# Graph network kernel: edge terms one group ahead in the gather stage, place one-hots after them, three places for the counting one-hots

## What was changed

TensorE makes the edge terms of group g+1 right after the row sums of group g, ahead of the counting work of group g. VectorE builds the place one-hots of group g+1 after the edge-term reductions of group g instead of before them. The counting one-hots get three places instead of two.

```diff
+HOTS = 3
...
-        c_hot = VQ[:, 2 * TILES:2 * TILES + 2 * GROUP * SLOTS].bitcast(BF16) \
-            .rearrange("p (s k n j) -> p s k n j", s=2, k=2, j=GROUP)
+        c_hot = VQ[:, 2 * TILES:2 * TILES + HOTS * GROUP * SLOTS].bitcast(BF16) \
+            .rearrange("p (s k n j) -> p s k n j", s=HOTS, k=2, j=GROUP)
...
             def first_layer(fixed):
                 zero_acc()
+                if fixed:
+                    wide_terms(0)
                 for g in range(GROUPS_IN):
                     if fixed:
-                        sum_fixed(g, wide_terms(g))
+                        sum_fixed(g)
+                        if g + 1 < GROUPS_IN:
+                            wide_terms(g + 1)
...
-                if k >= 2:
-                    dve.wait_ge(s_cnt, k - 1)
+                if k >= HOTS:
+                    dve.wait_ge(s_cnt, k - HOTS + 1)
...
             def fixed_group(g):
...
-                if g == 0:
-                    place_hots(0)
                 dve.wait_ge(s_rown, g + 1)
                 if g >= 2:
                     dve.wait_ge(s_used, 2 * (g - 1))
                 link(dve.tensor_tensor(rest, rows, ring_h[:, g % RING, 0:n, :], ALU.subtract))
                 dve.tensor_tensor(low, rest, parts_h[:, g % 2, 0, 0:n, :], ALU.subtract).then_inc(s_w, 2)
-                if g + 1 < GROUPS_IN:
-                    place_hots(g + 1)
...
                 edge_hots(1)
+                if weights_of is fixed_group:
+                    place_hots(0)
                 for g in range(GROUPS_IN):
                     weights_of(g)
                     if g + 2 < GROUPS_IN:
                         edge_hots(g + 2)
                     adapt_of(g)
+                    if weights_of is fixed_group and g + 1 < GROUPS_IN:
+                        place_hots(g + 1)
```

More of the change, by code:

```diff
@@ L1366, in cell_count @@
                 for j, t in enumerate(ts):
-                    mm = pe.matmul(bank(5, SLOTS, SLOTS), c_hot[:, k % 2, 1, :, j], c_hot[:, k % 2, 0, :, j],
+                    mm = pe.matmul(bank(5, SLOTS, SLOTS), c_hot[:, k % HOTS, 1, :, j], c_hot[:, k % HOTS, 0, :, j],
                                    start=(t == 0), stop=(t == TILES_IN - 1))
@@ L1400, in wide_terms, with sum_fixed @@
             def wide_terms(g):
[L1401 to L1420, removed]
+                pe.wait_ge(s_ohe, g + 1)
+                if g >= 1:
+                    pe.wait_ge(s_ejr, g)
+                if g == SWITCH:
+                    pe.wait_ge(s_kept, KEPT)
+                    pe.matmul(bank(4, BANK), zeros_b[:, 0:P], zeros_b[:, :], start=True, stop=False,
+                              skip_group_check=True)
+                for j, T in enumerate(tiles_of(g)):
+                    to = bank(7, EJ_W, at=j * EJ_W) if j < HEAD else bank(terms_bank(g), EJ_W, at=(j - HEAD) * EJ_W)
+                    for h in range(WIDE[T]):
+                        at = (FROM[T] + h) * EJ_W
+                        mm = pe.matmul(to, ohT_e[:, g % 2, h, j * P:(j + 1) * P], ej_p[:, at:at + EJ_W],
+                                       start=(h == 0), stop=(h == WIDE[T] - 1), skip_group_check=True)
+                mm.then_inc(s_ej, 1)
+            def sum_fixed(g):
                 pe.wait_ge(s_w, 2 * g + 2)
@@ L2301, in cell_hots @@
                 n, t = len(ts), ts[0]
-                if k >= 2:
-                    dve.wait_ge(s_cnt, k - 1)
+                if k >= HOTS:
+                    dve.wait_ge(s_cnt, k - HOTS + 1)
                 for i, of in enumerate((bucket, dst_b)):
-                    last = dve.tensor_tensor(c_hot[:, k % 2, i, :, 0:n],
+                    last = dve.tensor_tensor(c_hot[:, k % HOTS, i, :, 0:n],
                                              of[:, t:t + n][:, None, :].to_broadcast([P, SLOTS, n]),
```

## The program it belongs to

```python
# layer 0: gather a row per edge, scale it, sum by destination
h1 = jax.nn.relu(jnp.einsum('ni,rij->nrj', inputs, weight1) + bias1)
h2 = jnp.einsum('nrj,rjo->nro', h1, weight2)
msg = h2[src, rel_type] * norm
agg = jax.ops.segment_sum(msg, dst, num_segments=inputs.shape[0])
...
# layer 3: a term per edge, made from the embeddings of both ends
ei = emb[atom_z[src]]
ej = emb[atom_z[dst]]
adapt_logit = jnp.sum(ei * (ej @ adaptW.T), axis=-1, keepdims=True)
mj = node_mult[dst]
```

## Where the time went without the edit

| | before |
|---|---|
| median of 3 runs | 6429.44 us (6424.48 to 6429.62) |
| the profiled execution, its own time | 6417.15 us |
| its span | 6415.2 us |
| TensorE busy | 3780.4 us (59%) |
| VectorE busy | 4238.8 us (66%) |
| ScalarE busy | 2628.3 us (41%) |
| GpSimd busy | 4016.8 us (63%) |
| mean granted clock | 0.612 |

### Its profile

How to read it: one execution, slowest core, us unless ns; L and a number is a source line. 1 busy time by engine, 2 the same in 40 slices (tenths; PEclk the granted TensorE clock), 3 DMA queues, 4 the chain that set the end, 5 groups by cost and what they waited for, 6 DMA issues and landing times.

```text
span 6415.2 us, 114267 instructions
## 1 busy us (share of the span) xinstructions
PE 3780.4 (59%) x42464; PEld 2911.5 (45%) x42467; DVE 4238.8 (66%) x7618; ACT 2628.3 (41%) x5527; POOL 4016.8 (63%) x4023
## 2 busy tenths in 40 slices
PE   8244444544555445436666666666666666898885
PEld 7144444322222222214444444444444445887775
DVE  5555544666666666716666666666676677888999
ACT  2111111111111111224555555555555555788886
POOL 3766666666666666665555565565566565436996
PEclk7555555555555555555555566555555556999998
DMA  4555422222222222123333333333333334687775
GB/s 163 178 158 173 121 47 47 49 56 49 49 49 51 49 48 49 39 37 56 61 58 60 62 61 63 62 63 59 62 65 63 60 63 73 191 230 198 213 212 141
DMA packets 1135477, 575.83 MB, mean 90 GB/s; under 512 B 752611, under 2 KB 1074543, under 8 KB 1134785
## 3 DMA queue, kind: packets, MB, share of 16 engines
q1 hardware_dynamic: 1030017, 457.40, 29.8%
q0 software_dynamic: 104896, 110.96, 7.9%
HBM read 399.84 MB, written 168.16 MB: 89 GB/s over the span
## 4 chain that ended last, share of the span: by engine, by line
another core or an unknown queue 22%; DVE 19%; PE 17%; issue 16%; ACT 12%; POOL 10%; SPq 3%; DMA 1%; DVEq 0%; ACTq 0%; POOLq 0%
PE ps L1653 4%; ACT rb L1805 3%; DVE ps L2340 3%; PE ps L1425 2%; POOL meta_b L1203 2%; POOL meta_b L1200 2%; PE ps L1367 2%; ACT meta_a L1735 2%; PE ps L1467 2%; ACT at_table L1850 2%; ACT rb L1850 2%; POOL ring L1065 1%; DVE meta_a L2430 1%; DVE row_src L2503 1%
## 5 line engine op out<-in xcount | busy, mean ns | idle before, releaser
L1077 POOL DMA_INDIRECT by_src<-meta_a,row_src x1612 | 1628.1, 1010 | 1089.8 <-issue 452.5
L1065 POOL DMA_INDIRECT ring<-h_table,meta_b x1616 | 1651.9, 1022 | 856.9 <-issue 446.6
L1720 ACT ACTIVATE ring<-ring,meta_b 128x48 f32<-128x48 f32 x1616 | 386.2, 322 | 2093.8 <-DMA ring<-h_table,meta_b 2065.1
L1425 PE MATMUL ps<-ring,WX 128*128 128x48 bf16 x2188 | 420.7, 236 | 709.1 <-DVE row_src L2504 528.7
L1467 PE MATMUL ps<-meta_a,w1T 40*48 40x256 f32 x806 | 401.6, 593 | 541.6 <-DMA meta_a<-in_attrT 217.0
L1425 PEld LDWEIGHTS ps<-ring,WX 128*128 128x128 bf16 x2188 | 364.2, 166 | 739.0 <-DVE row_src L2504 552.8
L2870 DVE TENSOR_TENSOR meta_b<-big,ps 128x1152 bf16<-128x1152 bf16 (+1 forms) x546 | 698.8, 1280 | 0.0
L1607 PE MATMUL ps<-dst_i,meta_b 128*128 128x128 bf16 x2450 | 367.2, 291 | 424.0 <-ACT at_table L1850 174.9
L1559 PE MATMUL ps<-WX,meta_b 128*128 128x49 bf16 (+1 forms) x14742 | 580.2, 199 | 36.2 <-issue 32.3
L1559 PEld LDWEIGHTS ps<-WX,meta_b 128*128 128x128 fp8e4 (+1 forms) x14742 | 564.9, 107 | 39.9 <-issue 35.5
L1425 PE MATMUL ps<-row_src,WX 128*128 128x48 bf16 x4376 | 449.1, 233 | 114.3 <-issue 113.6
(11 more groups left out here) (396 smaller groups left out, 9482.2 us busy)
## 6 DMA issues: line engine op xcount, KB each, us to landing
by_src<-default SPq DMA_DIRECT2D x44, 1456.0 KB
meta_a<-by_src SPq DMA_DIRECT2D x229, 234.0 KB, 3.8
rb<-lo_rows SPq DMA_DIRECT2D x202, 256.0 KB
rb<-src_rows SPq DMA_DIRECT2D x273, 144.0 KB
rb<-dst_rows SPq DMA_DIRECT2D x273, 144.0 KB
meta_a<-in_attrT SPq DMA_DIRECT2D x402, 80.0 KB
ring<-h_table,meta_b POOLq DMA_INDIRECT x1616
by_src<-meta_a,row_src POOLq DMA_INDIRECT x1612
```

The costliest lines, as they stand in the source:

```text
L1065: pool.indirect_dma_start(ring[:, gg % RING, j, 0:width], None, table, bass.IndirectOffsetOnAxis(ap=index(g * GROUP + j), axis=0)) \
L1077: pool.indirect_dma_start(by_src, bass.IndirectOffsetOnAxis(ap=row_src[:, t:t + 1], axis=0), rec[:, q % RECS, j, :], None).then_inc(s_sc[q ...
L1425: mm = pe.matmul(acc_of(FROM[T] + h, FEAT), hot_w[:, g % 2, h, :, j], rows, start=False, stop=False, skip_group_check=True)
L1720: scaled = act.activation(row, row, ACT.Copy, scale=meta_b[:, t, M_NORM:M_NORM + 1])
```

## Expected

GpSimd was taken to set the gather stage's length, idling partly for ring places. VectorE's order -30, third place -20 and TensorE's order +15 summed to -35 us, so 6394 us, range 6335 to 6440 us.

## Timing with the edit

The edit saved 0.78% of the run time.

| | before | after |
|---|---|---|
| median, same comparison | 6422.31 us (10 runs) | 6370.40 us (6362.25 to 6384.36, 10 runs) |
| ratio | | 0.9922 (95% interval 0.9909 to 0.9935) |
| the profiled execution, its own time | 6417.15 us | 6383.57 us |
| its span | 6415.2 us | 6381.7 us |
| VectorE busy | 4238.8 us | 4229.0 us |

The change makes the kernel 52 us, 0.8%, faster. The last two rows are taken from GpSimd's timeline. The two profiles differ by 33.5 us; 29.4 us of that lie in the cell groups and 3.8 us in the step groups.

What follows compares the result with a forecast made beforehand.

Steps and rivals of the forecast that it cites:

- half of 61 us: Gather stage: 47 ring-place waits, each ended 1.3 us sooner, give 61 us at most; half, 30 us, was counted.
- a sixth of 132 us: VectorE's waits at the counting one-hots (L2305), 69.2 + 62.6 us: about a sixth, 20 us, was to reach GpSimd.
- What bounds the stage: Gather stage: GpSimd sets its length, busy 1651.9 us and idle 856.9 us, of which 446.6 us is untouched issue gap.
- VectorE's order, counted at 30 us: Place one-hots leave the front of the edge-term reduction, so a ring place comes free 1.3 us sooner: 30 us gained.
- TensorE's order, counted as 15 us lost: Edge terms ahead of the counting matmuls bring VectorE's counting scans their sums 1.2 us later: about 15 us lost.
- The third place, counted at 20 us by itself: A third place for the counting one-hots goes at VectorE's waits at L2305: 20 us gained.
- The way to the other side: VectorE late in most counting groups, 1.2 us new waiting in about 60: +70 us, near 6465 us; slower by over 0.2%: 0.20.

## Review

### Why the prediction was right, and one step of it wrong

**Outcome.** The forecast was 6394 us, 35 us faster; measured were 6370.4 us, 52 us faster. Direction and range held; the size was under by a third. That it came so near is in part luck: the parts were guesses (half of 61 us, a sixth of 132 us), one of them had the wrong sign, and one gives nothing by itself.

**What bounds the stage: right.** GpSimd gathers rows into a ring of four places, and its idle time beyond the gap between gathers is waiting for a place. The main cause of the measured gain is that these waits shrank from some 394 us (201.2 unnamed, 175.5 for VectorE's reduction, 17.1 for TensorE's sums) to some 355 us (208.7, 52.4 and 93.5 us). The unnamed waits were nearly all for TensorE's row sums too (199 of 201.2 us), so more than half of this waiting was for TensorE from the start, which the prediction's sum leaves out. The gain has two parts: VectorE's new order, and TensorE's new order together with the third place.

**VectorE's order, counted at 30 us: right.** The place one-hots, 1.1 us a group, no longer stand in front of the reduction that frees a ring place. With this alone the kernel was 0.43% faster, 27 us (interval 0.25 to 0.61%), and the wait for the reduction was 87.3 us, against 175.5 us in the kernel before. (The two profiles come from comparisons in which the kernel before differs by 1%; of two kernels compared side by side, the one with this order waited 29.1 us for the reduction from group 78 on, the one without it 60.8 us.) Added to the third place it brought 34 us, added to the third place and TensorE's order 37 us (0.9979 to 0.9922 of 6430 us). The size of the term held; that half of the 61 us would reach the time had no row behind it. This is half or more of the gain.

**TensorE's order, counted as 15 us lost: wrong.** The step that failed is "The edge-term matmuls were never late, so doing them earlier gains nothing". They were late in groups 8 to 77. On TensorE they stood behind the counting matmuls of the group before, and VectorE's destination one-hots waited for them: 153 us in these groups. The view of waits from 680 to 3400 us, of which the prediction used four rows, had this one too:

```profile
DVE WX L2398 <- remote: 158.4, 33, 11.1
```

The order made a circle. TensorE waited for the counting one-hots of a group (159.8 us in groups 8 to 77), made its edge terms only after counting with them, and VectorE waited for those edge terms before it built the next counting one-hots. With TensorE's new order and the third place TensorE's wait for the counting one-hots is 8.0 us (VectorE's old order) or 16.2 us (the whole change); it is 89 to 160 us in the four profiles beside them that lack one of the two or both. With the third place and VectorE's old order, making the edge terms early up to group 77 turned a ratio of 1.0000 (0.9988 to 1.0011) into 0.9947 (0.9929 to 0.9966), which is the clearest proof that it gains. Added to VectorE's order and the third place, TensorE's order brought 16 us more (0.9947 to 0.9922, the intervals overlap a little), in the profiles 27 us gained in groups 8 to 77 and 7 us lost from group 78 on. The edge terms are still not early: VectorE waits 326 us at the destination one-hots there with the whole change, and 408 us with TensorE's order alone put back. The prediction shows no row for its reading; the matmuls' recorded ends would bear it out, but they say little here, as the last section shows. The cost that was feared is real, but by the profiles it sits where counting steps and scans run: without VectorE's new order the groups from 78 on became 23 us longer (1501.5 to 1524.5 us), and using TensorE's order only up to group 77 turned a ratio of 0.9979 into 0.9947. With VectorE's new order beside it the cost was 7 us; a likely reason, only argued, is that the place one-hots now run while TensorE makes the scans' inputs.

**The third place, counted at 20 us by itself: right in size only beside TensorE's order.** Alone it gave nothing (1.0000, 0.9988 to 1.0011), and with VectorE's order nothing clear (0.9957 without it, 0.9947 with it). With three places VectorE passed the counting one-hots, where it had waited 219 us in groups 8 to 77, and waited as long for edge terms and row sums, which TensorE makes in an order of its own. With the two orders already in place the third brought 24 us (0.9959 to 0.9922), and in the profiles these groups became 28 us shorter (873.7 to 846.0 us). With two places and both new orders, VectorE stood 338 us at the counting one-hots (234.8 + 103.2). VectorE met TensorE at two points of one group, each point late by itself; taking away one handed its wait to the other. Six profiles agree: groups 8 to 77 took 873 to 878 us without TensorE's order or without the third place, and 846 to 847 us with both. GpSimd's wait for the reduction in these groups was 83.5 us before, 79.5 us with the third place alone, 62.6 us with both orders and two places, and 4.6 us with everything; its wait for the row sums rose in return, by name from 3.8 to 48.5 us. TensorE's pauses for which the profile names no wait were not fewer in the faster kernel (285 us before, 348 us with the whole change), so they don't explain its gain.

**The way to the other side** was new waiting of VectorE at the scans, +70 us, and a time of 6465 us. (With 70 us in place of the 15 us, the prediction's own terms add up to 6449 us.) The waiting came in full: the scans' waits from 680 us on rose from 351.5 us (260.4 + 91.1) to 436.6 us (252.1 + 184.5), by 85 us. But it did not reach the time: the groups with scans became 7 us longer by TensorE's order beside VectorE's new one, since VectorE waited less elsewhere (21 us instead of 108 us at the destination one-hots of these groups).

**Left open.** In single profiles the parts do not add up to the 52 us: 33 us are seen, nearly all in groups 8 to 77. The 27 to 37 us of VectorE's order stand on comparisons of whole kernels and can't be placed by stage: added to the third place it took 34.5 us off the profiled span, of which groups 8 to 201 hold 16 us and the scatter loop, whose code is the same, 17 us. TensorE's order by itself, with two places and VectorE's old order, was not measured.

### What to carry to other kernels

When two engines meet several times in one group of work, removing one meeting's wait proves nothing: price the pair, look for where the engine next needs the other, and look at the other engine's waits too. Here VectorE's waiting only moved from line to line, and TensorE's wait for VectorE told in which kernels groups 8 to 77 were shorter. Put what frees a shared buffer ahead of work that only the next group needs, and what the other engine waits for ahead of bulk work; test such an order in each stage by itself, since here TensorE's order paid some 27 us in one and cost 7 to 23 us in the next. An end that a trace only models can't show that a producer is in time; the consumer's wait can.

### What the runs showed of the hardware

TensorE's results reached those who waited several microseconds after the recorded ends. In the kernel before, the timeline has the row sums done by 2201.6 us and two sets of counting steps by 2203.0 and 2204.6 us (their last matmuls are L1308), but VectorE's scan, which waits for a set, starts only at 2207.79 us, and GpSimd's gather, which waits for the sums, at 2207.97 us (start us, us, engine, line, idle before and its releaser):

```profile
2202.50 0.54 PE L1308 MATMUL ps<-meta_a 50*128 50x403 bf16 x1
...
2204.07 0.54 PE L1308 MATMUL ps<-meta_a 50*128 50x403 bf16 x1
...
2207.79 1.06 DVE L2340 TENSOR_TENSOR_SCAN ps<-ps,carry,zeros_b 128x403 f32<-128x403 f32 x1 [5.76 <-remote]
2207.97 0.94 POOL L1065 DMA_INDIRECT ring<-h_table,meta_b  x1 [1.82 <-remote]
```

The trace also records when each semaphore was updated. The two sets of counting steps, 1.6 us apart by their recorded ends, came at 2207.77 and 2207.83 us, and the row sums at 2207.71 us. For the 202 groups' row sums the update came a median of 4.2 us after the recorded end of the last matmul in the kernel before (a tenth of them over 7.7 us), and 3.6 us in the changed one. This agrees with the Trainium skill, "Perfetto Trace Analysis", "Tensor Engine Instruction (MATMUL, LD_WEIGHTS)": the end of a TensorE instruction in a profile is an estimate from its size, and the semaphore update follows only once the writes are acknowledged. The page gives no figure for the distance, and why it is as long as 4 us is open.

There are also stretches in which TensorE starts only a matmul in 0.7 us or more with all its inputs made, here in the kernel before:

```profile
1431.88 0.24 PE L1425 MATMUL ps<-ring,WX 128*128 128x48 bf16 x1
1432.97 0.20 PE L1425 MATMUL ps<-row_src,WX 128*128 128x48 bf16 x1 [0.85 <-issue]
1435.06 0.20 PE L1425 MATMUL ps<-row_src,WX 128*128 128x48 bf16 x1 [1.89 <-issue]
1436.49 0.20 PE L1425 MATMUL ps<-ring,WX 128*128 128x48 bf16 x1 [1.23 <-issue]
1437.20 0.20 PE L1425 MATMUL ps<-row_src,WX 128*128 128x48 bf16 x1 [0.51 <-issue]
```

The neighbours run 0.06 us apart. VectorE stood idle for 7.62 us beside this stretch. No run here isolated what causes it.
